# State-space loop: norm statistics ahead of the loop, B and C split in PSUM, the residual added by TensorE, and one more C product on VectorE

## What was changed

The norm statistics of chunks 1 to 15 are computed once, before the loop, from rows that are read into buffers not yet in use (the ring and others), and GpSimd's loop starts behind them; the rows are read once more for the norm itself. The product x_conv @ W_x is one filling of 512 columns in two halves at steps 20 and 21 instead of two fillings of 256 columns at 18 and 20. The parts of B and C are no longer made by subtractions on VectorE: ScalarE copies the PSUM bank to BF16, TensorE adds the negative of that copy to the bank through a matrix `minus_mid` (then `minus_low`), and ScalarE copies what is left. The residual enters the output projection as a matmul with the identity, and ScalarE reads the sum out into `yo`. GpSimd multiplies 5 states of 16 by C and VectorE 11. Each filling's bank is now named in the table, the fillings stand at other steps, the deltas and softplus come one step later, and VectorE's C product stands behind both scans of the step.

```diff
-    BY_POOL = (1, 4, 6, 9, 12, 14)
+    BY_POOL = (2, 5, 8, 11, 14)
...
-    FIRST = (("turn", 0), ("turn", 1)) + tuple((name, k) for k in range(KI) for name in ("project", "convolve")) + (
-        ("xdbl", 0), ("xdbl", 1)) + tuple(("delta", k) for k in range(KI)) + b_of(*range(9)) + c_of(0) + tuple(
-        ("gate", k) for k in range(TB))
...
+    FIRST_ROWS, OTHER_ROWS = slice(0, TB), slice(TB, NH * TB)
+    EARLY_B, EARLY_C = 6, 3
+
+    FILLS = {0: (("back", 0, 0), ("back", 1, 1)), 1: (("turn", 0, 0), ("turn", 1, 1)), 2: (("b", 6, 0), ("b", 7, 1)),
+             3: (("b", 8, 0), ("b", 9, 1)), 4: (("back", 2, 0), ("back", 3, 1)), 5: (("b", 10, 0), ("project", 0, 1)),
+             6: (("b", 11, 0), ("project", 1, 1)), 7: (("b", 12, 1), ("convolve", 0, 0)), 8: (("c", 3, 1),),
+             9: (("b", 13, 1), ("project", 2, 0)), 10: (("b", 14, 1), ("convolve", 1, 0)), 11: (("b", 15, 1),),
+             12: (("c", 4, 1), ("project", 3, 0)), 13: (("convolve", 2, 1),), 15: (("convolve", 3, 0),),
+             17: (("gate", 0, 1),), 18: (("gate", 1, 0),), 20: (("xdbl", 0, 0), ("gate", 2, 1)), 21: (("gate", 3, 1),),
+             22: (("delta", 0, 1),), 23: (("delta", 1, 1),), 24: (("delta", 2, 1),), 25: (("b", 0, 1), ("delta", 3, 0)),
+             26: (("b", 1, 1), ("c", 0, 0)), 27: (("b", 2, 1), ("out", 0, 0)), 28: (("b", 3, 1), ("out", 1, 0)),
+             29: (("b", 4, 1), ("out", 2, 0)), 30: (("b", 5, 1), ("out", 3, 0)), 31: (("c", 1, 1), ("c", 2, 0))}
+    FIRST = (("turn", 0, 0), ("turn", 1, 1), ("project", 0, 0), ("convolve", 0, 1), ("project", 1, 0), ("convolve", 1, 1),
+             ("project", 2, 0), ("convolve", 2, 1), ("project", 3, 0), ("convolve", 3, 1), ("xdbl", 0, 0),
+             ("delta", 0, 1), ("delta", 1, 1), ("delta", 2, 1), ("delta", 3, 0), ("b", 0, 1), ("b", 1, 0), ("b", 2, 1),
+             ("b", 3, 0), ("b", 4, 1), ("b", 5, 0), ("c", 0, 1), ("c", 1, 0), ("c", 2, 1),
+             ("gate", 0, 0), ("gate", 1, 1), ("gate", 2, 0), ("gate", 3, 1))
     READ_AFTER = 1
...
+        room = [hc[:, r].rearrange("p a (t d) -> p (a t) d", d=D) for r in range(RING)]
+        room += [tile[:, 1, 2 * i:2 * i + 2].rearrange("p a (t d) -> p (a t) d", d=D) for tile in (delta, du, xc) for i in range(2)]
+        room += [yg[:, :, :], yo[:, :, :], xr[:, :, :]]
...
+            for G in range(1, NH):
+                eng.dma_start(room[G - 1], x_rows[G]).then_inc(x_seen, 16)
+            wait_filled(eng, 0, "turn", 1)
+            eng.dma_start(xt[:, :, :], x_rows[1]).then_inc(x_loaded, 16)
+            eng.wait_ge(stats_ready, 2)
+            eng.dma_start(xr[:, :, :], x_rows[0]).then_inc(xr_loaded, 16)
...
+
+                wait_filled(eng, G - 2, "out", TB - 1)
...
-            for G in (NH - 2, NH - 1):
                 for t in range(TB):
-                    wait_taken(eng, G, "out", t)
-                eng.dma_start(y_rows[G], xr[:, :, :]).then_inc(y_stored, 16)
-                eng.wait_ge(y_stored, 16 * (G + 1))
-                if G + 1 < NH:
-                    eng.dma_start(xr[:, :, :], x_rows[G + 1]).then_inc(xr_loaded, 16)
+                    wait_taken(eng, G - 2, "out", t)
+                eng.dma_start(y_rows[G - 2], yo[:, :, :]).then_inc(y_stored, 16)
+            eng.wait_ge(y_stored, 16 * NH)
 
...
             times_x(0, 0)
             softplus(0, 1)
+            eng.wait_ge(stats_ready, 2)
             for m in range(-2, LAST + 2):
...
+                elif name == "out":
+                    if k == 0:
+                        after(eng, y_stored, 16 * G)
+                    eng.activation(yo[:, k], src[:, 0:D], ACT.Copy).then_inc(done, 1)
...
             def high(G):
 
-                for k in range(2):
-                    wait_taken(eng, G, "xdbl", k)
+                b = bank_of(G, "xdbl", 0)
+                wait_filled(eng, G, "xdbl", 0)
                 if G >= 1:
                     after(eng, c_done, dve_before[STEPS * (G - 1)])
-                eng.activation(parts[0:3 * BC, G % 2], xd[0:3 * BC, :], ACT.Copy).then_inc(high_ready, 1)
+                eng.activation(parts[0:3 * BC, G % 2], side[0:3 * BC, b], ACT.Copy).then_inc(high_ready, 1)
+                eng.activation(xd[3 * BC:XD, :], side[3 * BC:XD, b], ACT.Copy).then_inc(dt_ready, 1)
 
             def middle(G):
-                eng.wait_ge(rest_ready, 2 * G + 2)
-                for r in (BC, 2 * BC):
-                    ins = eng.activation(parts[r:r + BC, G % 2], rest[r:r + BC, :], ACT.Copy)
-                ins.then_inc(mid_ready, 1)
+                eng.wait_ge(mid_left, G + 1)
+                eng.activation(parts[0:3 * BC, G % 2], side[0:3 * BC, bank_of(G, "xdbl", 0)], ACT.Copy).then_inc(mid_ready, 1)
+
+            def low(G):
+                b = bank_of(G, "xdbl", 0)
+                eng.wait_ge(low_left, G + 1)
+                eng.activation(parts[0:3 * BC, G % 2], side[0:3 * BC, b], ACT.Copy).then_inc(side_read[b], 1)
...
-            norm_scale(1)
+                if name == "delta" and k == 0:
+                    low(0)
+            norm_scale(1, OTHER_ROWS)
             norm_rows(1)
             for m in range(LAST + STEPS):
                 H, s = divmod(m, STEPS)
                 for name, k in fills_of(H, s - READ_AFTER):
...
+                    if s == 23:
+                        middle(H + 1)
+                    if s == 24:
+                        low(H + 1)
                 if s == 0 and H >= 1:
                     for name, k in fills_of(H - 1, STEPS - 1):
                         read_out(goal(H - 1, name, k), name, k)
                 if H < NH and s == 17:
                     silus(H)
                 if H < NH - 1:
...
-                    if s == 21:
-                        high(H + 1)
-                    if s == 23:
-                        middle(H + 1)
-                    if s == 25:
+                    if s == 26:
                         soft_exps(H + 1)
-                    if s == 26:
+                    if s == 27:
                         soft_logs(H + 1)
-                    if s == 14 and H + 2 < NH:
-                        norm_scale(H + 2)
-                    if s == 28 and H + 2 < NH:
+                    if s == 29 and H + 2 < NH:
                         norm_rows(H + 2)
...
+            def xdbl(G, kbs):
+
+                b = bank_of(G, "xdbl", 0)
+                if kbs[0] == 0:
+                    eng.wait_ge(xc_ready, G + 1)
+                    bank_free(G, "xdbl", 0)
+                for kb in kbs:
+                    mm = eng.matmul(side[0:XD, b], w_x[:, kb], xc[:, G % 2, kb], start=kb == 0, stop=kb == KI - 1,
+                                    skip_group_check=True)
+                if kbs[-1] == KI - 1:
+                    mm.then_inc(side_done[b], 1)
+
+            def take_off(G, minus, ready, left):
+
+                eng.wait_ge(ready, G + 1)
+                eng.matmul(side[0:3 * BC, bank_of(G, "xdbl", 0)], minus[0:3 * BC, :], parts[0:3 * BC, G % 2],
+                           start=False, stop=True, skip_group_check=True).then_inc(left, 1)
 
             def fill(G, name, k):
...
+                    wait_taken(eng, G, "xdbl", 0)
                     bank_free(G, name, k)
                     mm = eng.matmul(dst, pick[0:3 * BC, n:n + 1].broadcast_to([3 * BC, P]), parts[0:3 * BC, G % 2],
                                     start=True, stop=True)
                     for c in range(KI):
                         wait_taken(eng, G, "back", c)
                     bank_free(G, name, k)
+                    eng.wait_ge(xr_loaded, 16 * (G + 1))
+                    eng.matmul(dst[:, 0:D], ident[:, :], xr[:, k], start=True, stop=False)
                     for c in range(KI):
                         mm = eng.matmul(dst[:, 0:D], yg_cols[:, c, k * P:k * P + P], w_out[:, c],
-                                        start=c == 0, stop=c == KI - 1)
+                                        start=False, stop=c == KI - 1)
...
+            for name, k, b in FIRST:
+                if name == "xdbl":
+                    xdbl(0, range(KI))
+                    take_off(0, minus_mid, high_ready, mid_left)
+                    continue
                 fill(0, name, k)
+                if name == "delta" and k == 0:
+                    take_off(0, minus_low, mid_ready, low_left)
             for m in range(LAST + STEPS):
                 H, s = divmod(m, STEPS)
                 if 0 <= m - ADD_LAG < LAST:
                     add(m - ADD_LAG)
+                if H < NH - 1:
+                    if s == 21:
+                        xdbl(H + 1, range(KI // 2, KI))
+                    if s == 22:
+                        take_off(H + 1, minus_mid, high_ready, mid_left)
+                    if s == 23:
+                        take_off(H + 1, minus_low, mid_ready, low_left)
                 for name, k in fills_of(H, s - 1):
                     if name == "convolve":
                         convolve(goal(H, name, k), k, range(KC // 2, KC))
```

(136 more changed lines are left out.)

112 lines of the change are left out of this document (50 added, 62 removed).

## The program it belongs to

```python
x = L0_attn_a_hidden_states                            # (8, 1024, 256) f32
x = x + _L0_attn_a_ref(_layernorm(x), ...)             # gated recurrence
x = x + _L0_ffn_ref(_layernorm(x), ...)                # mixture of 16 experts
x = x + _L0_attn_b_ref(_layernorm(x), ...)             # the state-space layer, below
x = x + _L0_ffn_ref(_layernorm(x), ...)                # the experts again

def _L0_attn_b_ref(x, W_in, conv_w, conv_b, W_x, W_dt, b_dt, A_log, D, W_out):
    x_in, res = jnp.split(x @ W_in, 2, axis=-1)        # 512 inner channels each
    x_conv = silu(_causal_dw_conv(x_in, conv_w, conv_b))        # 4 taps
    dt, Bm, Cm = jnp.split(x_conv @ W_x, [DT_RANK, DT_RANK + N_STATE], axis=-1)   # 16, 16, 16
    delta = softplus(dt @ W_dt + b_dt)
    dA = exp(delta[..., None] * -exp(A_log))
    dBu = delta[..., None] * Bm[:, :, None, :] * x_conv[..., None]
    # scan over time: h = dA * h + dBu ; y = sum_n h[..., n] * C[..., n]
    return (y + x_conv * D) * silu(res) @ W_out
```

## Where the time went without the edit

| | before |
|---|---|
| time, median of 3 (lowest to highest) | 4615.55 us (4614.21 to 4621.15) |
| profiled execution, its own time; its span | 4613.28 us; 4611.4 us |
| whole span: busy PE, DVE, ACT, POOL | 3689.5, 2842.3, 1865.1, 2259.3 us |
| state-space block: first DMA issue, last store's issue | 1672.53, 3859.88 us |
| 2000 to 2106 us: busy PE, DVE, ACT, POOL; granted clock | 82.61, 93.49, 66.75, 94.02 of 106 us; 0.89 |
| VectorE in the block: norm statistics, low part of B and C, residual sums | 22.1 (x64), 18.6 (x16), 26.0 us (x64) |
| GpSimd in the block, beside the products with B and C: softplus sums, delta*x | 69.8, 75.7 us (x32 each) |

### Its profile

One profiled execution on the slowest core, in us unless ns is written; L12 is line 12 of the kernel. 1 busy time (PEld: TensorE's weight loads), 2 busy tenths in 40 slices (PEclk: granted clock), 3 DMA queues, 4 the chain that ended last, 5 costly groups with the idle time before them and its releaser, 6 DMA issues. The chain is left out here.

```text
span 4611.4 us, 48411 instructions
## 1 busy us (share of the span) xinstructions
PE 3689.5 (80%) x16458; PEld 2462.6 (53%) x16458; DVE 2842.3 (62%) x4292; ACT 1865.1 (40%) x2852; POOL 2259.3 (49%) x1173
## 2 busy tenths in 40 slices
PE   6999999972999977787777777777777867469999
PEld 3555555571766644454445454544444546456666
DVE  4545454368311117888888888888888887761111
ACT  3332222220211126666666666666656652112111
POOL 0000000000333317888888888888888883023332
PEclk8999999955799988898888889888888876559999
DMA  1000010050244410000000000000000003304443
GB/s 58 28 28 27 28 36 23 19 189 5 49 120 119 120 40 10 5 14 14 14 10 14 5 14 14 14 14 14 10 5 14 10 10 97 102 12 103 121 119 72
DMA packets 187655, 198.73 MB, mean 43 GB/s; under 512 B 37585, under 2 KB 174161, under 8 KB 187489
## 3 DMA queue, kind: packets, MB, share of 16 engines
q1 hardware_dynamic: 162912, 162.01, 11.3%
q0 software_dynamic: 24576, 34.62, 4.1%
HBM read 145.14 MB, written 51.45 MB: 43 GB/s over the span
## 5 line engine op out<-in xcount | busy, mean ns | idle before, releaser
L1404 POOL TENSOR_TENSOR b_hc<-b_du,b_b_all 128x1024 f32<-128x1024 f32 x512 | 1213.1, 2395 | 182.4 <-PE b_ps_y L1682 182.4
L1533 ACT ACTIVATE b_ps_a<-b_delta,b_a_log 128x512 f32<-128x512 f32 x1024 | 696.7, 690 | 687.5 <-DVE b_hc L1775 684.7
L1682 PE MATMUL b_ps_y<-b_ident,b_hc 128*128 128x128 f32 x4096 | 592.2, 292 | 66.3 <-POOL b_hc L1414 66.0
L1682 PEld LDWEIGHTS b_ps_y<-b_ident,b_hc 128*128 128x128 f32 x4096 | 524.6, 152 | 223.7 <-POOL b_hc L1414 118.2
L1775 DVE TENSOR_TENSOR_SCAN b_hc<-b_ps_a,b_carry,b_hc 128x512 f32<-128x512 f32 x512 | 627.6, 1267 | 18.0 <-POOL b_hc L1404 17.2
L1775 DVE TENSOR_TENSOR_SCAN b_hc<-b_ps_a,b_hc 128x512 f32<-128x512 f32 x512 | 601.9, 1210 | 11.2 <-POOL b_hc L1404 10.7
L1414 POOL TENSOR_TENSOR b_hc<-b_hc,b_c_some 128x1024 f32<-128x1024 f32 x192 | 453.9, 2364 | 125.5 <-DVE b_carry L1781 83.5
L1790 DVE TENSOR_TENSOR b_hc<-b_hc,b_ps_c 128x1024 f32<-128x1024 f32 x320 | 388.1, 1213 | 131.1 <-PE b_ps_c L1689 115.0
L228 POOL TENSOR_TENSOR a_sq<-a_hs 128x1024 f32<-128x1024 f32 x16 | 30.9, 1933 | 793.1 <-DVE a_hs L496 793.1
L360 PE MATMUL a_ring<-a_h,a_w_mlp 128*128 128x512 f32 x768 | 347.7, 614 | 0.0
L281 ACT ACTIVATE a_g<-a_ring,a_table 128x512 f32<-128x512 f32 x96 | 66.0, 687 | 466.1 <-PE a_ring L360 466.1
(11 more groups left out here) (371 smaller groups left out, 6437.8 us busy)
## 6 DMA issues: line engine op xcount, KB each, us to landing
f_w<-in_f_w SPq DMA_DIRECT2D x32, 1024.0 KB, 7.7
g_w<-in_f_w SPq DMA_DIRECT2D x32, 1024.0 KB, 7.5
a_xt<-in_x SPq DMA_DIRECT2D x16, 512.0 KB, 3.7
a_xr<-in_x SPq DMA_DIRECT2D x16, 512.0 KB, 4.7
x<-a_yt SPq DMA_DIRECT2D x16, 512.0 KB, 3.2
f_xt<-x SPq DMA_DIRECT2D x16, 512.0 KB, 4.5
rows_tab<-f_xn SPq DMA_DIRECT2D x16, 512.0 KB, 3.2
b_xt<-x SPq DMA_DIRECT2D x16, 512.0 KB, 3.8
```

The lines of the kernel that those rows point to most:

```text
L1404: eng.tensor_tensor(hc[:, u % RING], du[:, Hu % 2, 2 * i:2 * i + 2], b_all[:, n].unsqueeze(1).broadcast_to([P, 2, CH]), ALU.mult).then_inc ...
L1533: eng.activation(ps_a[:, q % BANKS], delta[:, H % 2, 2 * i + j], ACT.Exp, scale=a_log[:, 2 * i + j, n:n + 1]).then_inc(a_ready, 1)
L1682: mm = eng.matmul(ps_y[:, t, j * P:j * P + P], hc[:, m % RING, j, t * P:t * P + P], ident[:, :], start=False, stop=m % NS == NS - 1, is_tr ...
```

## Measured

New time over old: 0.9484, so faster.

| | before | after |
|---|---|---|
| time, median | 4616.03 us | 4378.53 us (4378.03 to 4378.57) |
| ratio to the kernel before, 95% interval | | 0.9484 (0.9467 to 0.9500) |
| span of the profiled execution | 4611.4 us | 4376.8 us |
| 2000 to 3500 us, of 1500: busy PE, DVE, ACT, POOL | 1129.5, 1303.7, 930.2, 1266.0 us | 1271.7, 1329.9, 1047.3, 1377.0 us |
| granted clock in it | 0.87 | 0.93 |

The change makes the kernel 237.5 us faster. Source lines have moved: the B product on GpSimd is now L1415, its C product L1425, the scan L1816, VectorE's C product L1831.

The account below looks back on a forecast made before the run. GpSimd and VectorE together, both about 88% busy, were taken to bound the loop. Gains of 13 us a chunk, 210 us, less perhaps 1 us a chunk and a start 8 us later, left about 185 us: 4430 us, range 4365 to 4520.

Parts of the forecast that it names:

- VectorE's work as a cause of GpSimd's waits: In the loop, VectorE sheds 173 us net, so GpSimd's waits for carry and scans mostly go: about 5 us a chunk.
- GpSimd's own work: GpSimd loses 32 C products of 2.36 us in the loop: 76 us in all, 4.7 us a chunk.
- TensorE's wait for Silu: TensorE stands 141.8 us before the x_dbl product until Silu is done; two steps later wins back 3.5 us a chunk.
- A later start of 8 us: The loop starts some 8 us later, behind the statistics of all chunks.
- the round trips between TensorE and ScalarE: Two round trips with ScalarE in TensorE's fixed order, with its other added work: perhaps 1 us a chunk net.
- The feared slow case: TensorE's in-order waits for the new copies hold sums and C spreads, both engines queue: about 4640 us; slower 0.05.

## Looking back

### Why the prediction was right, and where its sum was wrong

The forecast was 4430 us, between 4365 and 4520; the kernel took 4378.5 us. Direction and range were right. The gain was 237 us where 185 were forecast. That the total came this near is in part luck: two terms were priced far too high, and the order of VectorE's instructions, which was worth more than either measured, was not priced at all.

**The main cause.** The gain comes from work in VectorE's fixed order that stopped its scans, above all in steps 16 to 27 of a chunk, and with them ScalarE, TensorE and GpSimd, which wait on scans in turn. With all of VectorE's old duties and the old split of C products put back, and the rest of the change kept, the kernel took 4628.2 us, against 4378.5 with the change and 4616.0 before it. Put back one at a time they cost: the three subtractions 69 us, the old order of VectorE's instructions in a step (C product between the two scans, gated product ahead of them) 68 us, the norm statistics in the loop 46 us, one C product more on GpSimd 27 us, the residual sums 0 us. These are 210 us together; the other 40 us appeared only with all of them back.

**VectorE's work as a cause of GpSimd's waits.** The forecast said that VectorE sheds 173 us net and that GpSimd's waits for carries and scans would mostly go, 5 us a chunk. They did, and more: 125.5 us fell to 22.0 us, 6.5 us a chunk. The subtractions and the norm's small instructions matter by what they hold up and not by their size: in the kernel before the next scan stood 5.9 to 7.5 us behind the latter, four instructions that take 0.16 us each when alone. VectorE was no fuller than GpSimd before (88% each from 2000 to 2106 us), and after the change it is about as busy (1329.9 us of the 1500 from 2000 us on, before 1303.7): the loop got shorter with it.

**GpSimd's own work.** The forecast put 32 C products fewer at their full 76 us. Giving them back to GpSimd, with 39 us less work for VectorE, cost 27 us: GpSimd's waits for sums and in front of C products were 56 us shorter, those in front of softplus 16 us longer. This term was sized nearly three times too large for what it is worth alone.

**TensorE's wait for Silu.** The forecast took the 141.8 us that TensorE stood before x_dbl for a matter of where that product stands, and gave its move two steps later 3.5 us a chunk, 56 us. Moved back to its old step it cost 8 us, and TensorE waited 1.7 us there and not 11.8. This step failed in its reason. The wait named Silu, but Silu was late because ScalarE had waited 7.1 us for a scan, and the scan stood behind VectorE's four small norm instructions, of which the first lasted 6.6 us. One chunk of the kernel before bears this out: chunk 14, the only one that prepares a next chunk and has no norm to do in the loop, had a wait of 3.2 us there in place of 10.9 to 11.8. The order of VectorE's instructions had a share too: with that alone changed in the kernel before, TensorE waited 7.2 to 9.3 us in the chunks with a norm. And with all of VectorE's duties back but x_dbl at its new step, TensorE didn't wait for Silu at all, stood 58 us for the first copy of the split instead, and the kernel was no faster than before. The waits of GpSimd for sums fell all the same, from 182.4 to 123.7 us.

**What the forecast left out.** The diff moves VectorE's C product from between the two scans to behind both, and the gated product behind the first, and the forecast did not price it. The new order was worth 68 us in the changed kernel and 31 us alone in the kernel before. In the old place VectorE waited for TensorE's spread of C with a scan behind it (210 us of such waits against 78), and ScalarE, which may write the next decay only when a scan has freed a bank, waited 383 us against 153. The waits for the spread C, 115 us in the kernel before, stood in a row that the forecast used for another number.

**The costs.** A later start of 8 us was forecast. The first scan starts 6.4 us later (1761.5 against 1755.1 us), and GpSimd waits 10.5 us for the statistics. GpSimd's first B product starts 16 us later. What the statistics have to do with the first scan is open: with all but the norms of chunks 0 and 1 back in the loop, GpSimd started 12 us earlier and the first scan came at 1763.1 us all the same, behind the norm of chunk 1. One microsecond a chunk was set aside for the round trips between TensorE and ScalarE. TensorE's waits for them are 14 us in all, 0.9 us a chunk, with the lighter VectorE; with its duties back they were 58 us for the first copy alone. The feared slow case, TensorE's waits holding up everything, didn't come: in the loop TensorE is busy 85% and not 75% of the time.

**The clock.** TensorE's mean granted clock from 2000 to 3500 us rose from 0.87 to 0.93; a share of the time at the 1.2 GHz level went over to 2.4 GHz. Its long stand before x_dbl is gone, but that this raised the clock isn't shown, and no run isolates what the clock gave. The 68 us of the step's order appeared at an unchanged clock (0.884 and 0.883 over the span).

**What stays open.** Some 40 of the 250 us appear only when the duties stand together; which pair makes them wasn't tried. The norm is one candidate: in the loop of the changed kernel it cost 46 us, some 3 us a chunk, while in the kernel before the one chunk without it was 9.6 us shorter. The C product and the gated product were moved together only. The subtractions that were put back have other operands than those of before and took 84.2 us in place of 76.7, so their 69 us are not exactly those of the old ones.

### What to carry to other kernels

Follow a wait back more than one engine: TensorE's wait for Silu led back over ScalarE to VectorE's small norm instructions and the order of its work, and moving the product that waited was worth 8 us. On an engine that feeds a scan or another chain in fixed order, put what waits for a third engine behind the whole chain link and not inside it, and price each small instruction by what stands behind it. A busy share doesn't tell what relief is worth: GpSimd and VectorE were equally full, and 84 us of subtractions on VectorE cost 69 us, 76 us of products on GpSimd cost 27 us, and 26 us of residual sums on VectorE cost nothing.

### What the runs showed of the hardware

In these runs VectorE instructions that read two operands from SBUF waited for GpSimd's products, and the wait is part of their recorded duration. The norm's four-element instruction takes 0.16 us before the loop and 6.2 us (median) in the kernel before, and ends with a GpSimd product. A tensor_scalar of the same four elements, which reads one tensor, waited too in some chunks (2.27 us against 0.17). Subtractions of 32x512, put back into the changed kernel, take 0.68 us at best and 2.38 us at the median. VectorE's C product, which reads one operand from SBUF and one from PSUM, never shows it (1.22 us at most). The reduction to the carry takes 0.13 us at the median.

The Trainium skill, "SBUF — State Buffer", section "Who interferes with whom", says that a DVE instruction with two SBUF inputs contends with a GpSimd instruction that reads SBUF; the section "SBUF: two separate sides" of the same page says that whichever starts first has the shared port pair for the whole instruction and the other one blocks. The traces agree that such instructions wait. They differ on how long. In the kernel before, one four-element instruction outlasted all of three GpSimd products that followed one another without a gap, in 13 of its 14 chunks in the loop. In the changed kernel with the norm back in the loop the first small instruction waited for one product and the second for the next. A lone one waited for one product in 13 of 14 chunks, and the next scan then ran while GpSimd's products went on. What decides how many products one instruction waits for was not tried.
